# Six early banks counted at tiles 10 to 31 of the products, and one bank's copy on VectorE, in a graph layer kernel

### What does this kernel compute?

```python
msg = x[src] + edge_attr                                  # 206250 edges, 128 features, dst sorted
agg = jax.ops.segment_sum(msg, dst, num_segments=6250)
h = relu(agg @ W1 + b1) @ W2 + b2                         # then two normalisations
h = gelu(norm(h))
return layernorm(x + (h + x))
```

### What does the change do?

The six early banks are counted ahead of tiles 10, 14, 18, 22, 26 and 31 instead of 22, 27, 32, 37, 42 and 47. Bank 23 is left out of ScalarE's list and is copied by VectorE with `keep_bank`, placed in VectorE's order ahead of batch 0 of the next chunk; TensorE waits on a second semaphore for it.

```diff
-AHEAD_AT = (22, 27, 32, 37, 42, 47)
+COUNTED = 6
+COUNTED_AT = (10, 14, 18, 22, 26, 31)
+KEPT = (23,)
...
                 for k in range(AHEAD, BANKS):
-                    copy_bank(c, k, odd)
+                    if k not in KEPT:
+                        copy_bank(c, k, odd)
...
-                pe.wait_ge(banks_free, (c + 1) * BANKS)
+                pe.wait_ge(banks_free, (c + 1) * (BANKS - len(KEPT)))
+                pe.wait_ge(banks_kept, (c + 1) * len(KEPT))
                 pe.wait_ge(chunk_added, c + 1)
                 for q in range(NT):
                     if odd and q == LAST_TURN_Q:
                         turn_sums(first + (PER_PAIR - 1), 0)
-                    if q in AHEAD_AT and more:
-                        count_bank(c + 1, AHEAD_AT.index(q))
+                    if q in COUNTED_AT and more:
+                        count_bank(c + 1, COUNTED_AT.index(q))
...
+            def keep_bank(c, k):
+
+                dve.wait_ge(chunk_summed, c + 1)
+                dve.wait_ge(banks_done, c * BANKS + (k + 1 + CREDIT))
+                dve.tensor_copy(counts[:, :, k * NODES:(k + 1) * NODES],
+                                cps[k % RING][:, 0:NODES * NT].rearrange("p (n q) -> p q n", q=NT)
+                                ).then_inc(banks_kept, 1)
...
                     mark_pair(p, 6)
+                keep_bank(c, KEPT[-1])
+                if not last:
                     mark_batch(c + 1, 0)
                     join_keys(c + 2)
                     stage_row(c + 3)
...
                 put(first + 4)
                 mark_pair(p + 1, 0)
+                keep_bank(c, KEPT[-1])
                 mark_batch(c + 1, 0)
                 join_keys(c + 2)
```

More of the change, by code:

```diff
@@ L110, in gnn_kernel @@
     AHEAD_N = AHEAD * NODES
-    assert AHEAD * BANK <= EDGES_OF[2] and EDGES_OF[-1] == PAIRS + 1
+    assert AHEAD <= COUNTED and COUNTED * BANK <= EDGES_OF[2] and EDGES_OF[-1] == PAIRS + 1
     SPAN = 2 * P
@@ L292, in gnn_kernel @@
         banks_free = sem("banks_free")
+        banks_kept = sem("banks_kept")
         chunk_summed = sem("chunk_summed")
@@ L752, in count_bank @@
                 if k >= RING:
-                    pe.wait_ge(banks_free, c * BANKS + (k + 1 - RING))
+                    if k - RING in KEPT:
+                        pe.wait_ge(banks_kept, c * len(KEPT) + (KEPT.index(k - RING) + 1))
+                    else:
+                        pe.wait_ge(banks_free, c * (BANKS - len(KEPT)) + (k + 1 - RING - sum(j < k - RING for j in KEPT)))
                 for i in range(BANK):
@@ L767, in count_chunk @@
                 first = p * PER_PAIR + LEAD
-                for k in range(AHEAD, BANKS):
+                for k in range(COUNTED, BANKS):
                     count_bank(c, k)
@@ L796, in _ @@
             pe.wait_ge(x_split, NT // PIECE)
-            for k in range(AHEAD):
+            for k in range(COUNTED):
                 count_bank(0, k)
```

### What did one profiled run look like?

One profiled execution on the slowest core, in us unless ns is written; L12 is line 12 of the kernel. 1 busy time (PEld: TensorE's weight loads), 2 busy tenths in 40 slices (PEclk: granted clock), 3 DMA queues, 4 the chain that ended last, 5 costly groups with the idle time before them and its releaser, 6 DMA issues.

```text
span 776.5 us, 25426 instructions
## 1 busy us (share of the span) xinstructions
PE 688.2 (89%) x9447; PEld 624.4 (80%) x9447; DVE 619.9 (80%) x1049; ACT 445.7 (57%) x993; POOL 101.2 (13%) x68
## 2 busy tenths in 40 slices
PE   1975999999999999999999999999999999989650
PEld 1954988998889988899888998889988899868530
DVE  5787898888988889888898888988888888435684
ACT  1934467655676556765567655676556765325475
POOL 2143110111101111011110112101111011000000
PEclk9986999999999999999999999999999999999965
DMA  7867466255662566525665256652565535350006
GB/s 175 288 215 218 138 208 198 64 189 195 205 194 67 185 199 203 187 75 180 204 202 172 92 176 209 196 183 87 176 209 191 178 97 176 106 160 6 0 0 165
DMA packets 88984, 123.60 MB, mean 159 GB/s; under 512 B 8572, under 2 KB 84446, under 8 KB 88763
## 3 DMA queue, kind: packets, MB, share of 16 engines
q1 hardware_dynamic: 82220, 116.30, 47.0%
q0 software_dynamic: 5744, 5.38, 2.6%
q10 hardware_dynamic: 1000, 1.65, 0.8%
HBM read 119.23 MB, written 4.03 MB: 159 GB/s over the span
## 4 chain that ended last, share of the span: by engine, by line
PE 65%; DVE 13%; issue 8%; ACT 6%; DVEq 4%; DMA 3%; ACTq 0%; SPq 0%; POOLq 0%
PE bank L792 39%; PE bank L758 10%; DVE pool_m L1079 8%; PE bank L709 5%; ACT counts L583 4%; PE bank L842 3%; PE bank L852 3%; PE bank L681 3%; DVEq L1006 2%; PE bank L723 1%; DMA edges<-in_edge_attr_dram 1%; DMA agg<-in_dst_dram 1%; ACT pool_m L665 1%; DVE onehot L990 1%; DMA begins<-listed,tile_slot 1%
## 5 line engine op out<-in xcount | busy, mean ns | idle before, releaser
L583 ACT CAST counts<-bank 128x490 fp32r<-128x490 f32 x625 | 329.3, 593 | 237.1 <-PE bank L758 222.8
L792 PE MATMUL bank<-counts,x_hi 128*128 128x250 f32 x1225 | 309.0, 291 | 12.1 <-ACT counts L583 12.1
L792 PE MATMUL bank<-counts,x_lo 128*128 128x250 f32 x1225 | 293.1, 279 | 0.0
L1079 DVE TENSOR_TENSOR pool_m<-value_row,turned_lo 128x3328 bf16<-128x3328 bf16 (+1 forms) x125 | 229.3, 1835 | 64.8 <-PE bank L758 64.6
L792 PEld LDWEIGHTS bank<-counts,x_hi 128*128 128x128 f32 x1225 | 231.2, 189 | 17.8 <-ACT counts L583 17.8
L792 PEld LDWEIGHTS bank<-counts,x_lo 128*128 128x128 f32 x1225 | 231.8, 189 | 0.0
L758 PE MATMUL bank<-pool_m 128*128 128x98 bf16 x3125 | 199.2, 211 | 15.6 <-DVE pool_m L1079 15.6
L758 PEld LDWEIGHTS bank<-pool_m 128*128 128x128 bf16 x3125 | 159.2, 99 | 37.1 <-issue 16.3
L1079 DVE TENSOR_TENSOR pool_m<-value_row,turned_key 128x2548 bf16<-128x2548 bf16 (+1 forms) x125 | 179.8, 1439 | 0.0
L709 PE MATMUL bank<-edges,onehot 128*32 128x128 f32 x3228 | 121.1, 284 | 4.5 <-DMA edges<-in_edge_attr_dram 3.7
L476 POOL DMA_INDIRECT near<-listed,row_slot x27 | 53.6, 1986 | 512.2 <-DVE row_slot L1041 469.6
(11 more groups left out here) (153 smaller groups left out, 420.5 us busy)
## 6 DMA issues: line engine op xcount, KB each, us to landing
edges<-in_edge_attr_dram SPq DMA_DIRECT2D x134, 768.0 KB, 8.2
out_dram<-pool_m SPq DMA_DIRECT2D x6, 512.0 KB
agg<-in_dst_dram SPq DMA_DIRECT2D x1, 768.0 KB
agg<-in_src_dram ACTq DMA_DIRECT2D x1, 768.0 KB
listed<-agg ACTq DMA_DIRECT2D x1, 768.0 KB
begins<-listed,tile_slot POOLq DMA_INDIRECT x28, 4.1
near<-listed,row_slot POOLq DMA_INDIRECT x27
pool_m<-in_L_gnn_W_dram SPq DMA_DIRECT2D x2, 128.0 KB, 2.8
```

Of the source, the lines that this page charges most:

```text
L583: nc.scalar.copy(counts[:, :, at:at + NODES], cps[k % RING][:, 0:NODES * NT].rearrange("p (n q) -> p q n", q=NT)).then_inc(banks_free, 1)
L792: last = nc.tensor.matmul(sps[:, 0:CHUNK], part[:, q, :], counts[:, q, at:at + CHUNK], start=(q == 0 and part is x_hi), stop=(q == NT - 1 ...
L1079: last = dve.tensor_tensor(to[b % MARKED][:, 0:wide[1]], values[:, :, 0:n, :].to_broadcast(wide), of.to_broadcast(wide), ALU.is_equal)
```

### How long did it take before?

| | before |
|---|---|
| median of 3 runs | 779.25 us (778.49 to 780.11) |
| profiled execution | 778.32 us, span 776.5 us |
| busy: PE, DVE, ACT | 688.2 us (89%), 619.9 us (80%), 445.7 us (57%) |
| banks' copies on ScalarE, line 583 | 625 of 593 ns, 329.3 us |
| a stretch of products, 302.4 to 316.2 us of the span (13.80 us) | PE busy 13.69, DVE 11.01, ACT 4.75 |
| the counting that follows, 316.2 to 326.8 us (10.60 us) | PE busy 10.04, DVE 10.60, ACT 10.16 |
| VectorE additions that read PSUM | 60 columns 0.21 us, 190 columns 0.34 us, 250 columns 0.41 us |

### What did the forecast say?

ScalarE, full in the counting stretch, was taken to set the products' start, with a new TensorE stall at bank 0. 0.65 less 0.37 is about 0.28 us a chunk, over 24 chunks about 7 us: 772.5 us, range 766.5 to 778.5.

### Faster or slower?

The kernel now needs 1.7% less time.

| | before | after |
|---|---|---|
| median | 779.68 us (778.49 to 780.25, 4 runs) | 766.08 us (764.61 to 766.76, 4 runs) |
| ratio, 95% interval | | 0.9831 [0.9816, 0.9845] |
| span of the profiled execution | 776.5 us | 764.9 us |
| busy: PE, DVE, ACT | 688.2, 619.9, 445.7 us | 686.3, 637.0, 429.0 us |

The changed kernel is faster by 1.7%: 13.6 us by the two medians, 13.2 us by the ratio (0.9831 of 779.25 us, with an interval of 12.1 to 14.3 us); 7 us were forecast.

What follows compares the result with a forecast made beforehand.

Steps and rivals of the forecast that it cites:

- ScalarE is full and its last copies lead into the products: End of the counting stretch: ScalarE's copies run straight into the products; TensorE waits for them 11.8 us at 24 starts.
- Both halves together bring the products forward by 0.65 us a chunk: Counting stretch: one ScalarE copy less and bank 5 counted earlier start the products about 0.65 us a chunk sooner.
- the 0.5 us for the copy: Counting stretch: one copy of about 0.5 us a chunk is removed from ScalarE.
- the 0.3 us for the wait ahead of bank 20: Counting stretch: bank 5 counted some 4 us earlier removes VectorE's wait and with it 0.3 us before bank 20.
- VectorE's copy takes 0.65 us, ahead of batch 0 of the marks: Ahead of batch 0: VectorE's added copy of 490 columns takes about 0.65 us, estimated from its PSUM additions.
- TensorE stalls at bank 0 by 0.25 to 0.5 us, 0.37 on average: Products, tile 10: reached after 2.3 us, 2.6 in odd chunks; batch 0 ends at 2.6 to 3.1, stalling TensorE 0.25 to 0.5.
- about 1.4 us after its earliest start: Start of the products: with bank 23 counted at about 325.25, batch 0 can't end before about 1.4 us after this.
- The sum: Per chunk: 0.65 less 0.37 is about 0.28 us, over 24 chunks about 7 us, giving 772.5 us.
- The way to the other side: Bank 0 stalls a full 1 us, the ring uses up ScalarE's relief: 24 times 0.35 us lost, 787 us; slower 0.12.

### Why was the prediction right in direction and half the size?

The main cause of the 13.6 us: in the counting stretch, in which TensorE counts banks 6 to 24 of a chunk, ScalarE copies PSUM banks almost without a pause (busy 10.16 of 10.60 us before the change), and the products can't start before its last copy. The change takes one of 19 such copies a chunk from it. With that copy alone moved to VectorE the kernel took 767.05 us of 778.89, with the early tiles alone 776.09 us, and with both changes but a useless copy of the same size given back to ScalarE 775.62 us.

The events that matter, averaged over the chunks between 130 and 640 us (each pair: ahead of the products of an even / an odd chunk, us):

| kernel | bank 23 counted, after the last product | products start, after the last product | batch 0 of the marks ready, after the start of the products |
|---|---|---|---|
| before | 8.95 / 9.00 | 10.74 / 10.62 | 1.49 / 1.99 |
| early tiles alone | 8.37 / 8.64 | 10.55 / 10.60 | 1.31 / 1.66 |
| moved bank alone | 8.95 / 9.00 | 10.27 / 10.14 | 2.59 / 3.04 |
| both | 8.37 / 8.64 | 10.08 / 10.12 | 2.19 / 2.71 |

- *ScalarE is full and its last copies lead into the products.* Right, and shown by adding a copy back: about 10 us lost again, and the products start 0.47 us later in each chunk (10.08 to 10.55 us, 10.12 to 10.59).
- *Both halves together bring the products forward by 0.65 us a chunk.* Near in size: the products start 0.66 us (even chunks) and 0.50 us (odd) sooner, 0.58 on average. The terms behind it were less so: of the 0.5 us for the copy 0.47 and 0.48 came with the bank moved alone, of the 0.3 us for the wait ahead of bank 20 only 0.19 and 0.02 came with the early tiles alone. These had removed TensorE's 7.3 us of waiting for the marks, but its wait for ScalarE at the start of the products rose from 11.8 to 20.1 us.
- *VectorE's copy takes 0.65 us, ahead of batch 0 of the marks.* Right: 667 ns. In VectorE's queue it was free, since VectorE had been waiting 61.3 us in all for bank 5 and waited 36.7 us with the bank moved alone.
- *TensorE stalls at bank 0 by 0.25 to 0.5 us, 0.37 on average.* This is the term that was mis-sized. The products became longer by 0.12 us in odd chunks and 0.01 in even ones, 0.07 on average, so about 1.5 us in all and not 9. The error is in when VectorE's copy can begin. The prediction left bank 23 counted at its old time, 325.25 us, and moved only the start of the products forward, which puts the end of batch 0 at 2.6 to 3.1 us after that start. That is what the moved bank does alone: bank 23 stays at 8.95 / 9.00 us, and batch 0 is ready after 2.59 / 3.04. But in the whole change the early tiles also take away TensorE's wait ahead of bank 20, so that bank 20 starts 0.56 / 0.35 us sooner, and bank 23, three banks later, is counted 0.58 / 0.36 us sooner. So batch 0 is ready after 2.19 us in even chunks, where bank 0's turn comes after 2.44 and nothing stalls, and after 2.71 in odd ones, where the turn comes after 2.65 and bank 0 begins at 2.76. The prediction had credited the end of that wait to the start of the products and not to bank 23. (Its step "about 1.4 us after its earliest start" follows from none of its rows. From them, 325.25 plus 0.65 for the copy plus 3.28 for batch 0 is 329.18, which is 2.8 us after a start moved to 326.34 and so inside its 2.6 to 3.1.)
- *The sum.* With the measured terms, 0.58 less 0.07 is 0.51 us a chunk, 12.2 us over 24 chunks, against 7 forecast and 13.6 measured; by the interval of the ratio the gain is 12.1 to 14.3 us. What the rest of the 13.6 us is, if it is not scatter, is not shown.
- *The way to the other side, a stall of 1 us with ScalarE's relief used up by the ring of banks.* Neither part happened: the stall was 0.11 us in odd chunks and none in even ones, and the products started 0.58 us sooner.

On the copy itself the Trainium skill (Perfetto Trace Analysis, Optimizing Scalar/DVE Operations) gives an overhead of about 125 ns for VectorE on PSUM and about 51 ns for ScalarE, as time for which the engine is busy; the latency that a profile shows has about twice that, part of which overlaps with the next instruction. With 490 columns at the 0.96 and 1.2 GHz that the Trainium skill states (Trainium Kernel Development and Optimization, NeuronCore Architecture) an estimate of the busy time is 0.64 us and 0.46 us. To compare with it, take the time from the start of a copy to the start of the next instruction. On ScalarE it is 0.47 us (325.39 to 325.86 us in the kernel before), which agrees. On VectorE it is 0.58 us (320.07 to 320.65 us in the changed kernel), 0.06 below the estimate; the 0.667 us above is the whole latency. The bank costs VectorE more than it costs ScalarE; what made it a good trade is where each of the two waited, not how fast each is.

### What carries over to other kernels?

Two engines can be late side by side in one stage. The chain of waits names the one that came last at each step: here it gave VectorE's marks 9.5% and ScalarE's copies 4.6%, and taking away the marks' wait alone brought 2.8 us where moving a ScalarE copy alone brought 11.8. Look for the engine whose work has no pause between the stage's start and its end, and ask of each wait that goes away whether another queue is still behind it. And when a change shifts the start of a stage, ask for each event in the comparison which part of the change moves it: here the moved bank shifted the start of the products and the early tiles shifted bank 23, and only both together give the right distance between them.

### What did the runs show that was not expected?

A copy moved to an engine that is 80% busy cost that engine's users almost nothing: VectorE is the second busiest engine of the span, yet it had 61.3 us of waiting in one place, after the point where the copy was put in, and that waiting took up the 25 copies of 0.667 us (16.6 us). Also, the gains of the two halves, 2.8 and 11.8 us, add up to 14.6 us, more than the 13.6 us of both. In the counting stretches they add exactly: 0.19 and 0.47 us are 0.66, and 0.02 and 0.48 are 0.50. What the whole change loses against the sum is the 0.12 us in the products of odd chunks, about 1.4 us over 12 of them, and neither half alone has it: the early tiles alone leave batch 0 early, and the moved bank alone leaves bank 0 late. The waits do not add like this: the wait at the products is larger in the full change (8.6 us) than with the moved bank alone (0.5 us), because with the moved bank alone TensorE loses 7.2 us ahead of bank 20 and arrives later. A wait that shrinks or grows is no measure of the time won; the length of the stage is.
